# Unpacking 4-bit weights beside two attention stages: the multiply by the scales moves from VectorE to GpSimd

### What is the reference?

```python
def dequant_gptq(qweight, scales, zeros, groupsize):      # [K//8, N] int32, [G, N] fp16, [G, N//8] int32
    q = qweight[k // PACK, :] >> (k % PACK * 4)[:, None] & 15
    z = zeros[:, n // PACK] >> (n % PACK * 4)[None, :] & 15
    s = scales.astype(jnp.float32)
    zp = (z.astype(jnp.float32) + 1.0) * s
    return q.astype(jnp.float32) * s[g] - zp[g]            # g = k // 128
...
Wg = dequant_gptq(gate_qweight, gate_scales, gate_zeros, GROUPSIZE)   # 512 x 1376
Wu = dequant_gptq(up_qweight, up_scales, up_zeros, GROUPSIZE)         # 512 x 1376
Wd = dequant_gptq(down_qweight, down_scales, down_zeros, GROUPSIZE)   # 1376 x 512
gate = x2 @ Wg
up = x2 @ Wu
inter = gate * jax.nn.sigmoid(gate) * up
out = (inter @ Wd).astype(jnp.float16)
```

### What does the change do?

GpSimd multiplies by the scales. ScalarE then multiplies by 64 in place, in f32, and writes the high part in a second pass. VectorE keeps the codes and the difference. Nine pieces (0 to 8) are now unpacked in the attention and two (9 and 10) in the cross attention; 11 to 13 stay in the feed-forward. Piece 0 is unpacked around the first softmax, piece g + 1 in head group g, and piece 8 after the last.

```diff
-    LOOSE, TOTAL = 7, 14
+    LOOSE, TOTAL = 9, 14
...
     def codes(self, dve, m):
...
+        if m >= 1:
+            dve.wait_ge(self.diff, m)
         for j in range(8):
...
-        nc.vector.scalar_tensor_tensor(full, q, 1.0, z, ALU.subtract, ALU.subtract).then_inc(self.diff, 1)
-        dve.wait_ge(self.diff, m + 1)
-        nc.vector.scalar_tensor_tensor(full, full, SPLIT, self.scale[0:r, b, 0:width], ALU.mult, ALU.mult).then_inc(self.scaled, 1)
+        self.nc.vector.scalar_tensor_tensor(full, q, 1.0, z, ALU.subtract, ALU.subtract).then_inc(self.diff, 1)
+
+    def times_scale(self, pool, m):
+        name, lo, hi, n, r = self.pieces[m]
+        b, width = m % 2, (hi - lo) * n
+        full = self.full[0:r, 0:width]
+        pool.wait_ge(self.diff, m + 1)
+        self.nc.gpsimd.tensor_tensor(full, full, self.scale[0:r, b, 0:width], ALU.mult).then_inc(self.scaled, 1)
...
     def high(self, act, m):
         act.wait_ge(self.scaled, m + 1)
         kept, full = self.place(m, 0)
+        self.nc.scalar.activation(full, full, ACT.Copy, scale=SPLIT).then_inc(self.widened, 1)
+        act.wait_ge(self.widened, m + 1)
         self.nc.scalar.copy(kept, full).then_inc(self.high_ready, 1)
...  the attention: SyncE, ScalarE, VectorE, GpSimd
-                    if m % 2 == 1 and 2 <= m // 2 < Unpack.LOOSE:
-                        unpack.load(sp, m // 2)
+                    if m % 2 == 1 and 2 <= m // 2 + 1 < Unpack.LOOSE:
+                        unpack.load(sp, m // 2 + 1)
...
-                        if g > 0:
-                            unpack.high(act, g - 1)
+                        unpack.high(act, g)
...
+                unpack.codes(dve, 0)
                 softmax(1)
+                unpack.differences(dve, 0)
                 for g in range(G):
                     weights_low(g)
                     attended_low(g + 1)
                     if g + 1 < G:
                         softmax(g + 2)
-                    if g < G - 2:
-                        unpack.values(dve, g)
-                unpack.values(dve, G - 2)
+                    if g < G - 1:
+                        unpack.values(dve, g + 1)
+                unpack.values(dve, G)
...
-                for m in range(Unpack.LOOSE):
+                for m in range(Unpack.LOOSE - 1):
+                    unpack.times_scale(pool, m)
                     unpack.low(pool, m)
+                unpack.times_scale(pool, Unpack.LOOSE - 1)
...  the cross attention: ScalarE, VectorE, GpSimd
-                    if u in (1, 3, 5):
-                        unpack.high(act, first + u // 2)
+                    if u in (0, 3, 6):
+                        unpack.high(act, first - 1 + u // 3)
...
-                unpack.high(act, first + 3)
...
-                    if u < 6 and u % 2 == 0:
-                        unpack.codes(dve, first + u // 2)
-                    elif u < 6:
-                        unpack.scaled_values(dve, first + u // 2)
+                    if u in (0, 3):
+                        unpack.codes(dve, first + u // 3)
+                    elif u in (1, 4):
+                        unpack.differences(dve, first + u // 3)
...
-                        unpack.codes(dve, first + 3)
...
-                        unpack.scaled_values(dve, first + 3)
...
-                    if u in (2, 4):
-                        unpack.low(pool, first + u // 2 - 1)
+                    if u in (0, 3):
+                        unpack.low(pool, first - 1 + u // 3)
+                    if u in (1, 4):
+                        unpack.times_scale(pool, first + u // 3)
...
-                        unpack.low(pool, first + 2)
...  the feed-forward: VectorE, GpSimd
-                            unpack.scaled_values(dve, late[scaled_at.index(it)])
+                            unpack.differences(dve, late[scaled_at.index(it)])
...
-                for m in range(Unpack.LATE - 1, Unpack.TOTAL):
+                unpack.low(pool, Unpack.LATE - 1)
+                for m in range(Unpack.LATE, Unpack.TOTAL):
+                    unpack.times_scale(pool, m)
                     unpack.low(pool, m)
```

More of the change, by code:

```diff
@@ L2213, in __init__ @@
         self.scaled = s.sem("scaled")
+        self.widened = s.sem("widened")
         self.high_ready = s.sem("high_ready")
@@ L2242, in values @@
         self.codes(dve, m)
-        self.scaled_values(dve, m)
+        self.differences(dve, m)
     def codes(self, dve, m):
@@ L2255, in codes, with differences @@
         last.then_inc(self.z_ready, 1)
-    def scaled_values(self, dve, m):
-        nc = self.nc
+    def differences(self, dve, m):
         name, lo, hi, n, r = self.pieces[m]
```

### What did one profiled run look like?

How to read it: one execution, slowest core, us unless ns; L and a number is a source line. 1 busy time by engine, 2 the same in 40 slices (tenths; PEclk the granted TensorE clock), 3 DMA queues, 4 the chain that set the end, 5 groups by cost and what they waited for, 6 DMA issues and landing times. The chain is left out here.

```text
span 1316.7 us, 34332 instructions; the slowest of 8 cores (1292.6 to 1316.7 us)
## 1 busy us (share of the span) xinstructions
PE 1086.2 (82%) x14970; PEld 685.1 (52%) x14970; DVE 987.0 (75%) x1462; ACT 658.4 (50%) x962; POOL 385.2 (29%) x301
## 2 busy tenths in 40 slices
PE   2799999978999999988399999996636998956477
PEld 1466666645666666665244444443333765624464
DVE  2788888875688777776667549998983598879764
ACT  2355555564565555554122239997952455423121
POOL 0355555551333232433100012222650011114410
PEclk9798888998989787888599999997857999977689
DMA  6111111131121111100201012243427557412100
GB/s 148 30 51 45 42 49 49 37 80 57 47 71 60 62 46 58 52 20 19 81 25 41 1 48 101 96 138 123 160 72 206 152 171 232 153 42 52 53 10 17
DMA packets 55425, 98.50 MB, mean 75 GB/s; under 512 B 14476, under 2 KB 17644, under 8 KB 53900
## 3 DMA queue, kind: packets, MB, share of 16 engines
q1 hardware_dynamic: 55276, 96.31, 23.7%
HBM read 75.58 MB, written 20.71 MB: 73 GB/s over the span
## 5 line engine op out<-in xcount | busy, mean ns | idle before, releaser
L1803 PE MATMUL f0g_ps_w<-f0x_xqT,f0u_wgu 128*128 128x512 f16 (+1 forms) x1056 | 232.6, 381 | 5.3 <-ACT f0g_up L1865 4.0
L1803 PEld LDWEIGHTS f0g_ps_w<-f0x_xqT,f0u_wgu 128*128 128x128 f16 (+1 forms) x1056 | 105.6, 101 | 127.6 <-ACT f0g_up L1865 5.9
L1424 POOL TENSOR_TENSOR a_pr<-a_pr,a_cross_rs 128x1024 f32<-128x1024 f32 x32 | 60.5, 1912 | 156.6 <-DVE a_cross_rs L1297 156.6
L2082 POOL TENSOR_SCALAR f_inner<-f0g_gate_count,f0g_gate_par 128x512 f32<-128x512 uint16 (+1 forms) x44 | 33.9, 771 | 213.5 <-ACT f0g_gate_count L1855 213.5
L1136 ACT ACTIVATE a_pr<-a_sc 128x1024 f32<-128x1024 f32 x32 | 33.9, 1059 | 111.0 <-DVE a_sc L1287 110.9
L922 PEld LDWEIGHTS a_ps_s<-a_kp,a_full 32*64 32x64 f32 x4096 | 74.7, 150 | 27.7 <-issue 27.7
L922 PE MATMUL a_ps_s<-a_kp,a_full 32*64 32x32 f32 x4096 | 79.7, 233 | 10.9 <-issue 10.8
L811 PE MATMUL a_ps_qkv<-a_w_all,f0w_wd 128*128 128x512 f16 (+1 forms) x384 | 75.1, 359 | 14.7 <-DVE f0w_wd L57 14.7
L1283 DVE TENSOR_REDUCE a_cross_mx<-a_ps_s 128x32 f32<-128x1024 f32 x32 | 39.1, 1222 | 53.1 <-PE a_ps_s L922 53.1
L1844 ACT ACTIVATE f_inner<-f0g_ps_w 128x512 f32<-128x512 f32 (+1 forms) x44 | 26.3, 598 | 90.5 <-PE f0g_ps_w L1803 90.5
L811 PEld LDWEIGHTS a_ps_qkv<-a_w_all,f0w_wd 128*128 128x128 f16 x384 | 40.4, 106 | 46.7 <-issue 20.0
(11 more groups left out here) (337 smaller groups left out, 2726.8 us busy)
## 6 DMA issues: line engine op xcount, KB each, us to landing
up_scratch<-f0g_up SPq DMA_DIRECT2D x40, 256.0 KB, 2.5
f0x_xqT<-up_scratch SPq DMA_DIRECT2D x10, 1024.0 KB, 4.8
x_after<-a_xn SPq DMA_DIRECT2D x32, 256.0 KB, 2.2
h_stage<-in_latent_q SPq DMA_DIRECT2D x8, 1024.0 KB, 7.8
h_stage<-in_latent_o SPq DMA_DIRECT2D x8, 1024.0 KB, 8.7
a_xt<-in_x SPq DMA_DIRECT2D x16, 256.0 KB, 3.3
a_xt<-x_after SPq DMA_DIRECT2D x16, 256.0 KB, 2.8
f0u_xg<-x_after SPq DMA_DIRECT2D x16, 256.0 KB, 2.6
```

The lines of the kernel that those rows point to most:

```text
L1424: nc.gpsimd.tensor_tensor(part, part, cross.per_row(cross.rs, g).unsqueeze(2).broadcast_to([P, 2 * cross.SLOTS, cross.SPAN]), ALU.mult).th ...
L1803: mm = pe.matmul(ps_w[0:r, bank, :], wgu[:, a, m, c, it * P:it * P + r], xqT[:, g, b, c, :], start=(c, a, b) == products[0], stop=(c, a, b ...
```

### How long did it take before?

| | |
|---|---|
| three runs | 1305.0, 1309.68, 1312.12 us (median 1309.68) |
| the profiled execution | 1318.67 us, span 1316.7 us (slowest core; all 1292.6 to 1316.7) |
| mean granted TensorE clock, core 0 | 0.859 |
| busy, whole span | PE 1086.2, DVE 987.0, ACT 658.4, POOL 385.2 us |
| attention over latents | about 1010 to 1177 us of the span |
| cross attention | about 1177 to 1257 us |
| feed-forward | about 1257 to 1317 us |
| VectorE, one piece of 1376 columns | codes 0.93, zeros 1.43 (eight operations), difference 1.59, scales 1.59 us |
| VectorE, one piece of 1024 columns | codes 0.66, zeros 1.22, difference 1.22, scales 1.23 us |
| ScalarE, high part | 1.34 us (1376 columns), 1.05 us (1024) |
| GpSimd, low part | 2.80 us (1376 columns), 2.13 us (1024) |

### What happened to the run time?

Slower: a run takes 1.3% more time than it did.

The kernel after took 1323.55 us (median of four runs, 1320.08 to 1331.22) against 1307.34 (four runs, 1302.16 to 1312.12): a ratio of 1.0133 with a 95% interval of 1.0071 to 1.0194, so slower by more than half a per cent. The prediction was 1320 us, slower.

What follows compares the result with a forecast made beforehand. It took VectorE to bound the attention and cross attention, and the chain through the piece the feed-forward. 1310 + 18 - 10 + 4 = 1322; since GpSimd may slip into VectorE's gaps, it said 1320 us, range 1304 to 1333.

Steps and rivals of the forecast that it cites:

- The hold in the attention, +2.8 - 1.6 us a piece: Attention over latents: VectorE's low parts of the weights stand still for most of GpSimd's multiply, +1.2 us a piece.
- the low part later in the softmax, up to +1.5: Attention: the low part starts 1.3 us later, behind ScalarE's second pass, and covers more of the softmax, up to +1.5 us.
- The two added pieces, +7: Attention: the first falls into idle time, +1 us; the other costs VectorE codes, difference and lock, +6 us.
- the end, +1: The end of the attention adds about 1 us.
- The attention as a whole, +18: Attention over latents, VectorE setting the pace at 18.89 of 20 us busy: +18 us in all.
- The cross attention, -10: Bound by VectorE; loses two pieces (5.5, 4.3 us) and two multiplies (1.2 each), GpSimd's work gives some back: -10 us.
- The feed-forward, +4: Chain through the piece, longer by GpSimd's multiply and two ScalarE passes: +2 us each for two pieces, little for the last.

Runs made afterwards that it cites:

- the second comparison: The kernels before and after, both unchanged, timed again on another occasion with more runs: ratio of after to before 1.0019 (0.9973 to 1.0066).

### Why was the prediction right, and where it was not?

**The main cause.** The change takes the multiply by the scales from VectorE and gives it to GpSimd, and GpSimd's multiply keeps VectorE standing in the attention over latents: that is 10 of the 14.6 us by which this stage grew on cores at the full granted clock, and it is shown by leaving the multiply out. With it cut to eight columns and everything else as in the kernel after, the attention on such cores took 163.9 us instead of 174.1. With the multiply back on VectorE and the new placement of the pieces kept, it took 164.4 us, and the kernel 0.9946 of the kernel before; with the new engines at the old places 175.0 us and 1.0074. The second part of the loss is the feed-forward, 6.2 us longer, on cores at either clock; the cross attention gives 4.0 us back. Cutting the multiply takes away two things at once, the hold on VectorE and the wait of ScalarE for the product; the trace speaks for the first, as ScalarE waited only 4 to 5 us for the product in the whole stage (eight cores of the kernel after). The account of VectorE over the attention, busy us and mean ns by group, first a core of the kernel before at 1.00, then one of the kernel after at 1.00:

```profile
L57 DVE SCALAR_TENSOR_TENSOR m_wq<-h_stage,m_wq 128x2048 f16<-128x2048 f32 x8 | 18.3, 2288 | 5.7 <-ACT m_wq L52 5.7
L57 DVE SCALAR_TENSOR_TENSOR h_out_weights<-h_stage,h_out_weights 128x2048 f16<-128x2048 f32 x8 | 18.3, 2285 | 0.1
...
L2269 DVE SCALAR_TENSOR_TENSOR f_full<-f_full,f_scale 128x1376 f32<-128x1376 f32 x7 | 11.1, 1591 | 0.2
...
L2714 DVE TENSOR_TENSOR m_sc<-m_sc,m_mx 128x512 f32<-128x512 f32 x8 | 8.7, 1093 | 0.3
...
L2721 DVE TENSOR_TENSOR m_pr<-m_pr,m_rs 128x512 f32<-128x512 f32 x8 | 5.5, 692 | 0.3
```

```profile
L57 DVE SCALAR_TENSOR_TENSOR h_out_weights<-h_stage,h_out_weights 128x2048 f16<-128x2048 f32 x8 | 30.1, 3763 | 1.2 <-ACT h_out_weights L52 1.2
L57 DVE SCALAR_TENSOR_TENSOR m_wq<-h_stage,m_wq 128x2048 f16<-128x2048 f32 x8 | 22.1, 2758 | 4.4 <-ACT m_wq L52 4.4
L2269 DVE SCALAR_TENSOR_TENSOR f_full<-f_q,f_z 128x1376 f32<-128x1376 int32 (+1 forms) x9 | 14.0, 1550 | 4.7 <-POOL f_wu L2293 4.1
L2722 DVE TENSOR_TENSOR m_sc<-m_sc,m_mx 128x512 f32<-128x512 f32 x8 | 13.2, 1650 | 0.3
...
L2729 DVE TENSOR_TENSOR m_pr<-m_pr,m_rs 128x512 f32<-128x512 f32 x8 | 7.2, 906 | 0.3
```

The multiply leaves: -11.1 us. The same sixteen splits of weights take 52.2 instead of 36.6: +15.6. The centring and the scaling of the softmax, which now meet more of GpSimd: +4.5 and +1.7. Codes and differences of two more pieces: about +8. In sum +19, and VectorE's busy time over the stage rose from 124.1 to 142.7 us on these cores (the stage itself from 153.1 to 170.6). Operations with one source in PSUM did not grow (the mask addition, 0.68 us before and after; the parts of the attended values, mean 417 and 410 ns). The Trainium skill, page "SBUF — State Buffer", section "Who interferes with whom", says the same: a VectorE instruction with two SBUF inputs contends with a GpSimd instruction that reads SBUF, the port pair that they share is an exclusive lock, and issue order decides who waits. The trace agrees: in one head group GpSimd waits first, its record 4.77 us long for 2.8 us of work, then VectorE, 4.88 for 2.28.

One head group shows what the hold costs and where it is hidden. From the start of VectorE's sum of one softmax to that of the next (timeline; core 3 of the kernel before and core 6 of the kernel after, both at 1.00, then core 6 of the kernel before and core 5 of the kernel after, both at 0.81):

```profile
1043.64 0.69 DVE L2717 TENSOR_REDUCE m_sm<-m_pr 128x8 f32<-128x512 f32 x1 [0.69 <-ACT m_pr L2642]
1059.99 0.69 DVE L2717 TENSOR_REDUCE m_sm<-m_pr 128x8 f32<-128x512 f32 x1 [0.70 <-ACT m_pr L2642]
```

```profile
1031.32 0.69 DVE L2725 TENSOR_REDUCE m_sm<-m_pr 128x8 f32<-128x512 f32 x1 [0.69 <-ACT m_pr L2651]
1049.44 0.69 DVE L2725 TENSOR_REDUCE m_sm<-m_pr 128x8 f32<-128x512 f32 x1 [0.69 <-ACT m_pr L2651]
```

```profile
1065.98 0.69 DVE L2718 TENSOR_REDUCE m_sm<-m_pr 128x8 f32<-128x512 f32 x1 [0.70 <-ACT m_pr L2643]
1083.73 0.69 DVE L2718 TENSOR_REDUCE m_sm<-m_pr 128x8 f32<-128x512 f32 x1 [0.70 <-ACT m_pr L2643]
```

```profile
1043.99 0.69 DVE L2725 TENSOR_REDUCE m_sm<-m_pr 128x8 f32<-128x512 f32 x1 [0.70 <-ACT m_pr L2651]
1061.74 0.69 DVE L2725 TENSOR_REDUCE m_sm<-m_pr 128x8 f32<-128x512 f32 x1 [0.70 <-ACT m_pr L2651]
```

At 1.00 it is 16.4 us before and 18.1 after, and 14.9 with the multiply cut to eight columns. At 0.81 it is 17.7 us before and after, and as much with the placement alone, with the engines alone and with eight columns: there TensorE's matmuls fill the time in which VectorE is held. (On the two such cores of the kernel before this holds for the group shown; the one ahead of it took 19.1 us.) The longest groups are those in which the clock falls to the lower level, as in the next one on core 5 of the kernel after, 24.2 us with 6.8 us of it at that level.

**The hold in the attention, +2.8 - 1.6 us a piece, and the low part later in the softmax, up to +1.5, in all +10: right in kind and in sum, not in its parts.** A single meeting costs VectorE 2.6 us, but the splits grew by 15.6 us over nine pieces, 1.7 us a piece, which is 4.5 us more than the 11.1 given away; the softmax lost 6 us, where up to 9 was allowed. Together that is 10.7.

**The two added pieces, +7, and the end, +1: they do not add up like that.** With the new placement alone, the multiply still on VectorE, they cost 4.9 us. But the engines alone, without an added piece, made the attention as long (175.0 us) as the whole change did (174.1), and there VectorE's busy time grew by only 4 us. So +18 agrees with the 18.6 us of VectorE's busy time and less well with the stage, which grew by 14.6 us, and that the two are near is in part luck: how much of the growth is the hold, how much waits for ScalarE and how much the lower clock in short stretches, no run separates.

**The attention as a whole, +18: right for a core at full clock only.** The step took VectorE for the engine that sets the pace because it was busy 18.89 of 20 us on core 0, a stretch of little more than one head group; in the same row TensorE is busy 20.00 of 20. Over the whole stage that core had VectorE busy for 125.5 of 160.1 us and TensorE for 141.8. VectorE is ahead by little: a head group takes 14.9 us where it is not held up, and 15.6 to 16.4 in the kernel before. That profile had all eight cores at 1.00 in that part of the stage. At 1.00 the change costs 14.6 us (159.5 to 174.1), or 16 without the two cores whose clock fell half-way. At 0.81 the means differ by 3 (178.6 on two cores to 181.6 on eight, which range from 175 to 188). That is too little to be told from zero, and it fits the head groups above: at 0.81 TensorE sets the pace, and on the slowest core of the kernel after TensorE is busy 167 and VectorE 134 of 186 us. The times of all runs say the same of the whole program. Of the cores whose mean granted clock over the program was 0.89 to 0.90, those of the kernel before took 1290.9 us (40 cores) and those of the kernel after 1305.7 (14); at 0.87 to 0.88 it was 1308.1 (97) and 1315.2 (32). So a fast core loses 15 us and a slower one 7, most of which is the feed-forward. The metric takes the slowest core, which is mostly one of the latter. The 1.3% of the first comparison is more than these 7 us; its kernel before took 1307.34 us, and 1318.0 and 1323.5 in the means of later series, and the cores' clocks in three of its four runs are not known, so why it was that fast stays open.

**The cross attention, -10: wrong, it gained 3.8 us.** The step that failed was to call the stage bound by VectorE for 40.78 us busy out of 51 and to count nearly all of the removed work (two pieces of 5.5 and 4.3 us, two multiplies of 1.2) as gain. VectorE's busy time over the stage fell by 17 us on core 5, and the stage shrank by 3. Windows of the whole stage, kernel before, then after:

```profile
1172.30:1252.70 80.40, 46.07 (x248) 30.62 (x248) 66.81 (x94) 21.83 (x22) 29.59 (x17) 0.61 0.16 43
```

```profile
1186.30:1263.40 77.10, 44.33 (x248) 29.35 (x248) 49.78 (x71) 23.46 (x24) 29.96 (x18) 0.63 0.09 25
```

Behind the removed work runs a chain across the engines, here in the kernel after (timeline), where VectorE waits 5.54 us with no work of a piece in between:

```profile
1234.38 1.21 DVE L2951 TENSOR_REDUCE c_qsm<-c_qs 128x16 f32<-128x1024 f32 x1
...
1235.95 1.90 POOL L3009 TENSOR_TENSOR c_qs<-c_qs,c_qrs 128x1024 f32<-128x1024 f32 x1 [1.78 <-DVE c_qrs L2955]
...
1237.90 1.97 PE L2863 MATMUL c_ps_t<-keep_ident,c_qs 128*128 128x128 f32 x8 [2.37 <-POOL c_qs L3009]
...
1239.66 1.71 PE L2880 MATMUL c_ps_f<-h_wvu,c_sq 128*128 128x2 f32 x8
...
1241.41 0.17 DVE L2968 TENSOR_SCALAR c_nn<-c_ps_f 128x8 f32<-128x8 f32 x1 [5.54 <-PE c_ps_f L2880]
```

With the new placement alone the stage took 74.6 us, 5.8 less than before: that is what the two pieces were worth, not 9.8. The multiply on GpSimd and the pass of 64 on ScalarE give back 1.8 of it (76.4), and without the pass the stage took 74.2, so it is the pass.

**The feed-forward, +4: right in its mechanism, too small; it measured +6.2.** The term was 2 us for two pieces and nothing to speak of for the last. The chain that ended last in the kernel after (start, us):

```profile
1275.90 1.15 DVE f_full L2269
1277.05 0.07 issue
1277.12 2.14 POOL f_full L2276
1279.26 0.02 issue
1279.28 1.07 ACT f_full L2286
1280.34 0.02 issue
1280.37 1.04 ACT f_wd L2288
1281.41 0.29 ACT f1m_th L3130
```

GpSimd's 2.14 us stand where VectorE's multiply took 1.24, and ScalarE passes twice: 2.0 us more from the difference to the tanh. The last piece (96x512) costs 1.1 us more by the same steps (2.0 us from its difference to the tanh before, 3.1 after). Together that is 5.1 of the 5.5 us by which the stage grew on this core (60.5 to 66.0); on other cores it grew by up to 8, and why is open.

**The sum.** 1320 us with a range of 1304 to 1333 held the 1323.55 us, and some of that is luck: the attention was right for the clock of one profile, the cross attention was off by 6 us and the feed-forward by 2, and in the second comparison the slowest core lost 0.2%, not the 0.8% of the forecast.

### What carries over to other kernels?

Before an elementwise operation moves from VectorE to GpSimd, look at VectorE's next operations. Where they read two SBUF operands, as here, the move can lose: VectorE gave 1.6 us away and waited up to 2.6, and ScalarE's and GpSimd's longer chain delayed the feed-forward by 6 us. A stage in which one engine is 80% busy need not shrink by what that engine loses; follow one unit across the engines first. And look at the granted clock of every core, and at the second busiest engine, before reading a bound off a profile: a head group took 14.9 us where VectorE was not held and 16.4 to 18.1 where it was at 1.00, and 17.7 with or without the hold at 0.81, unless the clock fell. The new placement without the new engines was the better half of the change: with it alone the kernel took 0.9946 of the time before.

### What did the runs show of the hardware?

The granted clock of the first 50 us of the attention was 1.00 or 0.81 by pairs of cores in all eight profiles, and it varied from run to run with the same code: in the second profile of the kernel before, cores 0 to 5 had 1.00 there and cores 6 and 7 had 0.81; in the first, all eight had 1.00. Cores 0 and 1 of that second profile then went down to 0.81 about half-way. In the kernel after it was set before the changed code ran: core 5 had 0.81 already in the 8 us that begin 8 us after the start of the stage, where VectorE's instructions are those of before. It is worth 19 us of attention in the kernel before. The first attention of the program (130 to 255 us) shows the same: in the first profile of the kernel before cores 0 to 5 had 0.81 to 0.83 there and cores 6 and 7 1.00.

The Trainium skill, page "TensorE: Matmul & The Clock Gate", section "Seeing it yourself", tells of a third ratio, 13/16 or 81.2%, to which a peak-current limit takes a whole die under dense matmuls on several of its cores. The value agrees with the 0.81 of these rows; that it takes a whole die does not, as cores 4 and 5 kept 1.00 for 90 us while cores 6 and 7 of the same die were at 0.81. Why one pair is held and another not stays open; no run here tried it.
